# A bias sum before a split, a pruning round in another turn, and ones multiplied in pauses at the close

## The edit

GpSimd's bias sum for tile 2 of batch 0 moves from behind the fourth split of query and key to before it, and its copy of batch 1's rows into the pruning buffer moves ahead of a split of weights. TensorE's second step of first scores moves behind two projections. The pruning round of batch 1 that stood before the turns is taken out there; the first turn's own round begins without an earlier one, and the seventh turn of batch 0 (b = 0, n = 12) has a round in its first half. At the close TensorE multiplies ones by ones into an unused bank, eight times before the last turn's side step, eight times before attention's rows are transposed, four times behind it.

```diff
--- before.py
+++ after.py
@@ -525,6 +525,8 @@
             fill_weights(PAIRS - 2, last_w_ready)
             fill_weights(PAIRS - 1, last_w_ready)
             split_qk(2)
+            pool.wait_ge(marked, 1)
+            add_ff(0, 2)
             split_qk(3)
             pool.wait_ge(wide_done, 1)
 
@@ -556,11 +558,9 @@
                 pool.sem_inc(xn_copied, -1)
                 add_bias(b)
 
-            pool.wait_ge(marked, 1)
-            add_ff(0, 2)
-            fill_weights(2)
             pool.wait_ge(marked, 2)
             fill_work(1)
+            fill_weights(2)
             for g in range(HEADS):
                 b, n = divmod(g, H)
                 if g % 2 == 0:
@@ -1116,10 +1116,10 @@
             pe.wait_ge(qk_read, 3)
             project(3)
             pe.wait_ge(v_read, FIRST_GROUPS)
-            scores(0, 1)
             project_early(4)
             pe.wait_ge(part_copied, 4)
             project_early(5)
+            scores(0, 1)
             pe.wait_ge(qk_read, 4)
             scores(0, 2)
             pe.wait_ge(part_copied, KEPT_PARTS)
@@ -1215,6 +1215,7 @@
                     side_step(p, n)
                 values(p)
                 if not ahead:
+                    keep_warm(8, bank[2][:, 0:P])
                     side_step(p, n)
                 if part_of(2 * p + 1) < LOOP_PARTS:
                     pe.wait_ge(ib_read, p + 1)
@@ -1287,7 +1288,9 @@
                 if first:
                     pe.wait_ge(side_read, SIDE_STEPS)
                     pe.wait_ge(w1_ready, E)
+                    keep_warm(8, bank[2][:, 0:P])
                     attention_rows(B - 1)
+                    keep_warm(4, bank[2][:, 0:P])
                 else:
                     down()
                 experts_start()
@@ -1454,8 +1457,6 @@
             v.memset(mark[:, 0:1], 0.0).then_inc(marked, 1)
             biased(0, FIRST_ORDER[1:])
             dve.wait_ge(filled, 1)
-            pick_best(again=False)
-            mark_best()
 
             def wide4(i):
                 return wide[:, i, :].unsqueeze(1).to_broadcast([P, NT, C])
@@ -1603,14 +1604,15 @@
                 b, n = divmod(2 * p, H)
                 ahead = p + 1 < PAIRS_ALL
                 pruning = b + 1 < B and n < ROUNDS - 1
-                if pruning:
-                    pick_best()
+                first_half = pruning or (b == 0 and n == ROUNDS - 1)
+                if first_half:
+                    pick_best(again=p > 0)
                 invert(p)
                 if not ahead:
                     route_pick()
                 if ahead:
                     biased(p + 1, ORDER[0:2])
-                if pruning:
+                if first_half:
                     mark_best()
                 if n == ROUNDS - 1 and b + 1 < B:
                     prune_wait((3, 2))
```

## The computation

```python
S = jnp.where(keepS[None], jnp.maximum(att[:, 0], 0.0), 0.0)
FF = jnp.cumsum(jnp.roll(S, 1, axis=-2).at[:, 0, :].set(0.0), axis=-2)
att = att - FF[:, None]
sorted_idx = jnp.argsort(jnp.where(causal[None], FF, jnp.inf), axis=-1)
sel = i[None, :] < jnp.minimum(memory_budget - 1, i + 1)[:, None]   # budget 102
keep = keep.at[batch, row, sorted_idx].set(sel) | jnp.eye(T, dtype=bool)[None]
y = softmax(jnp.where(keep[:, None], att, neg_inf)) @ v             # then w_proj, residual
x = x + xattn(layernorm(x), ctx); x = x + ffn(layernorm(x))         # 8 experts, one per token
```

## The kernel as it stood

| | |
|---|---|
| median of three runs | 588.5 us |
| the profiled execution | 587.21 us, span 585.5 us, mean granted TensorE clock 0.995 |
| busy | TensorE 556.8 us (95%), VectorE 451.2 (77%), ScalarE 362.8 (62%), GpSimd 255.8 (44%) |
| MAX8 (L1359) | x208, mean 483 ns |
| MATCH_REPLACE8 (L1367) | x208, mean 480 ns |

### One profiled run, no edit

One profiled execution on the slowest core, in us unless ns is written; L12 is line 12 of the kernel. 1 busy time (PEld: TensorE's weight loads), 2 busy tenths in 40 slices (PEclk: granted clock), 3 DMA queues, 4 the chain that ended last, 5 costly groups with the idle time before them and its releaser, 6 DMA issues. The chain is left out here.

```text
span 585.5 us, 11197 instructions
## 1 busy us (share of the span) xinstructions
PE 556.8 (95%) x3404; PEld 380.3 (65%) x3404; DVE 451.2 (77%) x1611; ACT 362.8 (62%) x936; POOL 255.8 (44%) x378
## 2 busy tenths in 40 slices
PE   7999979999999999999999989999989999999995
PEld 6666755656665666666566656666656777877674
DVE  2899899999679999769999856558667658487543
ACT  3775777778888888887888878777761031311201
POOL 2667746443562444364353455668840111102102
PEclk9999999999999999999999999999998999999999
DMA  8200100000000000000000000011000000000000
GB/s 280 122 1 1 74 36 2 1 1 2 2 2 2 1 2 2 2 0 2 2 2 2 0 3 1 1 36 58 17 2 1 1 0 20 1 0 19 1 18 18
DMA packets 6202, 10.73 MB, mean 18 GB/s; under 512 B 841, under 2 KB 3433, under 8 KB 5890
## 3 DMA queue, kind: packets, MB, share of 16 engines
q1 hardware_dynamic: 6146, 10.05, 5.0%
HBM read 7.43 MB, written 2.62 MB: 17 GB/s over the span
## 5 line engine op out<-in xcount | busy, mean ns | idle before, releaser
L739 ACT ACTIVATE prob<-neg,low 128x384 f32<-128x384 f32 (+3 forms) x256 | 140.8, 555 | 20.6 <-DVE low L1409 20.6
L1367 DVE MATCH_REPLACE8 work<-best,work 128x131 f32<-128x131 f32 (+1 forms) x208 | 97.5, 480 | 0.0
L1359 DVE MAX8 best<-work 128x8 f32<-128x131 f32 (+1 forms) x208 | 88.9, 483 | 5.6 <-POOL work L447 4.8
L961 PE MATMUL bank<-ident,prob 128*128 128x128 f32 x640 | 86.2, 273 | 4.3 <-ACT prob L739 3.4
L744 ACT COPY probT<-bank 128x512 f32<-128x512 f32 x160 | 87.1, 586 | 3.0 <-PE bank L961 3.0
L429 POOL TENSOR_TENSOR qkl<-qk,qkh 128x512 fp32r<-128x512 f32 x64 | 82.3, 1286 | 11.8 <-POOLq L395 11.1
L961 PEld LDWEIGHTS bank<-ident,prob 128*128 128x128 f32 x640 | 73.5, 140 | 19.2 <-issue 7.2
L464 POOL CAST qkh<-qk 128x512 fp32r<-128x512 f32 x64 | 39.5, 616 | 98.3 <-ACT qk L679 98.3
L940 PE MATMUL bank<-probT,VP 128*64 128x128 f32 (+3 forms) x512 | 76.0, 439 | 0.0
L1409 DVE CUSTOM_DVE_ANT_0 neg<-bank,room 128x512 f32<-128x512 f32 (+3 forms) x128 | 56.0, 484 | 21.7 <-PE bank L928 21.6
L1409 DVE CUSTOM_DVE_ANT_0 neg<-bank,bias 128x512 f32<-128x512 f32 (+3 forms) x128 | 55.6, 482 | 12.0 <-PE bank L928 11.8
(11 more groups left out here) (220 smaller groups left out, 1126.9 us busy)
## 6 DMA issues: line engine op xcount, KB each, us to landing
w<-in_w SPq DMA_DIRECT2D x1, 2048.0 KB
parts<-probT SPq DMA_DIRECT2D x6, 256.0 KB, 2.0
qk<-parts SPq DMA_DIRECT2D x6, 256.0 KB, 2.6
x<-in_x SPq DMA_DIRECT2D x4, 256.0 KB, 6.2
w_in<-in_w_in SPq DMA_DIRECT2D x1, 1024.0 KB, 5.6
out<-bias SPq DMA_DIRECT2D x3, 256.0 KB, 2.3
w_proj<-in_w_proj SPq DMA_DIRECT2D x1, 512.0 KB
w_in<-in_w_v SPq DMA_DIRECT2D x1, 512.0 KB
```

Of the source, the lines that this page charges most:

```text
L739: activation(tile(prob[h], t), tile(neg[h], t), ACT.Exp, scale=-1.0, bias=low[h][:, t:t + 1], accum_out=total[:, t, h:h + 1]).then_inc(exp ...
L961: ins = nc.tensor.transpose(to[:, first + (t - k) * P:first + (t - k + 1) * P], prob[h][:, QOFF[t] + k * P:QOFF[t] + (k + 1) * P], ident[: ...
L1359: v.max(best[:, t, :], row).then_inc(pick_own[t], 1)
L1367: v.match_replace(row, best[:, t, :], row, MARK).then_inc(pick_own[t], 1)
```

## Expected

The prediction took TensorE's start of the first turn and the last batch's close, where engines hand over in sequence, to set the time. Its terms, -3.4 + 1.0 + 1.3 = -1.1 us, gave 587.4 us, range 585.0 to 589.6.

## Measured

About level: a run takes 0.4% less time than it did.

The changed kernel took 586.69 us, the median of eleven runs (585.34 to 588.24), against 588.5 for the kernel before on the same chip; the ratio is 0.996 with a 95% interval of 0.9944 to 0.9975. That is faster by 1.8 us, 0.3% by the medians and 0.4% by the ratio.

What follows compares the result with a forecast made beforehand.

Steps and rivals of the forecast that it cites:

- likeliest case: Whole kernel: 587.4 us, inside the bound of no change; chance of same 0.52, faster 0.36, slower 0.12.
- what the clock gives back: At the close: some six split products at 0.40 instead of 0.63 us return 1.2, score products ahead about 0.5.
- The front: TensorE's start of the first turn: idle times of 0.61 and 2.80 us both gained, 3.4 us; nothing starts before 75.64.
- VectorE's first sums: Ahead of the first turn: they come earlier with the bias sum ahead of the split; no size given.
- The seventh turn: The returning round, 3.5 to 3.9 us of VectorE work, partly fills 1.59 us of idle time; 1.0 us lost.
- The close: Last batch: ones delay it 0.8 + 1.2 + 1.0 = 3.0 us, the clock returns part; 1.3 us lost.
- The predicted way to slower: Close and seventh turn: ones fail to hold the clock and the turn loses all 3.5 us: 590.5; slower 0.12.

## Review

### Why the prediction was right, and where its terms were off

The prediction was 587.4 us, with 585.0 to 589.6 as its range; 586.69 lies in it. Its sum had three terms: 3.4 us gained at the front, 1.0 lost where the pruning round comes back in the seventh turn, 1.3 lost at the close. Its likeliest case, no change within 0.3%, was missed narrowly if at all: the kernel is faster by 0.3% by the medians (588.5 to 586.69) and 0.4% by the ratio, whose interval reaches from 0.25% to 0.56%. Between the two profiled executions every term had the right sign, and all three were off by 0.2 to 0.4 us to the same side. That the total is off by no more than 0.7 us is in part luck, as two misses offset each other. Compared at one mean granted clock the changed kernel is about 0.6 us ahead, where the sum without what the clock gives back (-3.4 + 1.0 + 3.0) has it 0.6 behind. The clock was to give back 1.7, and the higher mean clock of the changed kernel (0.9951 against 0.9928) is worth about 1.2, by an estimate from the spans that the kernel before took at 0.989 and at 0.994 to 0.995.

**Main cause.** The kernel is faster because the pruning round moved. This round of batch 1, which VectorE ran between the front and the first turn, held TensorE's next scores for 2.80 us. Taken out of there, it frees the start of the turns; the kernel before with this move alone took 585.39 us against 588.36, was 2.87 us shorter from the end of pruning to the second reciprocal, and gave back 0.84 around the seventh turn. The rest of the front's gain of 3.78, 0.91 us, came with the bias sum and TensorE's order; these two alone left the kernel at 587.67 us, a ratio of 0.9997.

**The front, predicted -3.4 us, measured -3.78.** The sum counted two waits of TensorE as gained, 0.61 us ahead of the first turn's transposes and 2.80 for VectorE; the profile shows neither any more. It also held that TensorE's work ahead of the transposes is the same in another order, so that nothing starts before the ones ahead of the first turn end, at 75.64. The transposes do wait for the ones (75.53, and the ones end at 72.93 + 2.50 = 75.43), but the step missed in time: the ones themselves begin 0.41 us earlier after the end of pruning (72.93 - 68.22 = 4.71 instead of 73.14 - 68.02 = 5.12). With the bias sum and TensorE's order changed and nothing else they begin after 4.74, so this is the order's or the sum's, and not the round's.

**VectorE's first sums, predicted earlier: wrong for the first.** Of the eight sums of scores and bias ahead of the turns the first starts later (72.45 instead of 71.26), the second, and the others behind it, earlier (73.08 instead of 74.01). GpSimd's bias sum now runs while VectorE marks the next tile. The timelines, GpSimd's row of the changed kernel first, then VectorE's:

```profile
70.02 1.07 POOL L439 TENSOR_TENSOR bias<-work,F_all 128x384 f32<-128x384 f32 x1 [0.43 <-DVE work L1393]
```

```profile
70.14 1.11 DVE L1393 SCALAR_TENSOR_TENSOR work<-work,drop 128x128 f32<-128x128 f32 x1
71.39 0.87 DVE L1402 TENSOR_TENSOR bias<-work,F_all 128x512 f32<-128x512 f32 x1
```

and the same marking in the kernel before, where GpSimd ran nothing from 69.40 to 70.80:

```profile
69.95 0.28 DVE L1390 SCALAR_TENSOR_TENSOR work<-work,drop 128x128 f32<-128x128 f32 x1
```

It took 0.28 us there and 1.11 beside GpSimd's sum; the addition behind it took 0.87 instead of 0.69. The Trainium skill, on the page "SBUF — State Buffer" (section "SBUF: two separate sides"), says that VectorE and GpSimd share a pair of ports under an exclusive lock, which an operation of VectorE with two inputs in SBUF needs against one of GpSimd that reads SBUF, so that the later one waits for the whole instruction. The trace agrees: VectorE's marking begins 0.12 us behind GpSimd's sum and ends 0.16 behind it (71.25 against 71.09).

**The seventh turn, predicted +1.0, measured +0.81.** The stretch from the sixth reciprocal to the seventh grew by 1.59 us, the next shrank by 1.34, the one behind grew by 0.56. The idle time took most of some 3.5 us of VectorE work: waits of 1.59, 1.08 and 0.36 us in that turn are gone, and a new one of 0.61 came.

**The close, predicted +1.3, measured +0.92.** The sum set 3.0 us of delay by the twenty products of ones at the close against 1.7 that the full clock gives back. Both were set too high. TensorE's rows, before and then after:

```profile
441.45 0.60 PE L1236 MATMUL bank<-maskT,sel 8*128 8x512 bf16 x2
...
444.73 0.80 PE L1261 MATMUL bank<-qkh,w1h 128*128 128x512 f32 x1
...
449.06 0.50 PE L1261 MATMUL bank<-qkl,w1h 128*128 128x512 f32 x1
```

```profile
441.12 0.60 PE L1237 MATMUL bank<-maskT,sel 8*128 8x512 bf16 x2
...
447.22 0.50 PE L1262 MATMUL bank<-qkl,w1h 128*128 128x512 f32 x1
```

Counted from the last reciprocal (431.82 before, 429.00 after) the mask's transposes, behind the first eight products of ones, came 0.63 us later, attention's rows, behind the next eight, 1.63, and the spread of the mask, behind the last four, 2.49: that is the delay, where 3.0 was predicted. Each eight hold the next product back by 1.89 us (434.41 to 436.30, 437.81 to 439.70), not by the 2.0 of the sum. The first of the experts' products came 2.02 later (443.93 - 429.00 against 444.73 - 431.82), because 0.47 came back in the products ahead of it, and the first product of the second expert 0.98 later (447.22 - 429.00 against 449.06 - 431.82). So the return by the clock, predicted as 0.5 in the products ahead and 1.2 in the experts', was 0.47 + 1.04. The ones cost more than they give: without them the changed kernel took 584.39 us instead of 586.69.

Of that 1.2 the prediction's working was six of the experts' products, each taking 0.63 us at half clock instead of 0.40, which would be 1.4; in the profile of the kernel before some five of them ran so.

The predicted way to slower, ones that fail to hold the clock and a seventh turn that loses all 3.5 us, did not occur in the profile. The 590.5 us put on that way do not follow from the prediction's own terms: 3.0 us for the ones with nothing given back, 3.5 lost and 3.4 gained make 591.6. Around the experts' first products of batch 0 the granted clock was 1.00 in the changed kernel and 0.50 in the same kernel without the ones. That 0.50 is the lower of its two levels, 1.2 of 2.4 GHz. The Trainium skill says on the page "TensorE: Matmul & The Clock Gate" (section "Wait — 56ns, not 53.3ns?") that products of 512 columns start 426.7 ns apart at 1.2 GHz. The trace agrees: without the ones they started 0.43 us apart (442.28, 442.71, 443.14) and, at full clock, 0.23 apart (444.27, 444.50), a little above the page's 215.7 ns.

### What to carry to other kernels

Work on a slower engine that stands ahead of the first turn of a pipeline costs what the other engine waits for it, here 2.80 us of TensorE for a pruning round of some 3.5 on VectorE. Moved into a turn where that engine waits for another, most of it is free: with the round moved alone 2.87 us were gained for 0.84. Dummy products that hold a clock cost the chain what exceeds the pause (1.89 us of ones in a pause of 1.19 came out as 0.63 later): weigh their time on the chain (2.35 us here) against what the half clock costs (1.43 us in the profile of the kernel before), both read from the same stage, and in more than one execution. Where executions differ by the granted clock, compare them stage by stage, or at one clock.

### What the runs showed of the hardware

The fall of the clock is not a property of the program alone. A close without ones, with the same pauses of 1.19 and 0.77 us in TensorE's work, ran at 0.50 for over 2 us in the kernel before (153.68 us), at 1.00 up to 579 us in the kernel with only the round moved (152.25), and at 0.50 or 0.51 from 443.88 to 449.88, with a second fall between 552 and 556, in the kernel with only the bias sum and TensorE's order changed (156.92). In that last execution the two falls cost 156.92 - 152.25 = 4.67 us, more than the 2.35 of the ones. A wait for VectorE in the first turn was followed by half clock in two executions (2.25 and 2.78 us long), where the kernel before went through the same wait of 2.80 at full clock. How often each occurs was not counted beyond the six profiled executions. The share of the clock in the 1.8 us between the medians is therefore an estimate, about 1.2 us by the mean granted clocks (0.9951 over the changed kernel's eleven runs, 0.9928 over 31 of the kernel before), and whether the ones made that difference stays open: without them the changed kernel's mean was 0.9935 over eight runs.
